# New order tables for five engines, and two groups named in three waits, in a retention and mixture-of-experts kernel

## The chip, the cores and the metric

The kernel runs on the 8 cores of one Trainium2 chip, 4 on each of two dies. Every core works on its own 256 of the 2,048 tokens; no core waits for another. The time is device microseconds (us) of the slowest core, so a run is as long as its worst core.

## What is computed

All numbers are float32. `xn` is the normalised input; the output is the input plus a two-layer retention network of `xn` plus a mixture of eight experts (two of them per token) and two shared units. Cut to what matters:

```python
xn = layernorm(x)                                    # 2048 tokens x 128
for i in range(2):                                   # retention
    q, k, v, xo = split(layer_norm(h, ln1) @ proj_w[i] + proj_b[i], 4)   # 16 heads of 8
    scores = einsum('bhld,bhmd->bhlm', q, k) * decay  # decay[l, m] = gamma_h ** (l - m), causal
    ret = einsum('bhlm,bhmd->bhld', scores, v)
    h = h + (ret * silu(xo)) @ reto_w[i] + reto_b[i]
    h = h + gelu(layer_norm(h, ln2) @ ffn1_w[i] + ffn1_b[i]) @ ffn2_w[i] + ffn2_b[i]
experts = sum(cw[:, e] * ((silu(xn @ w1[e].T + b1[e]) * (xn @ w3[e].T + b3[e])) @ w2[e].T + b2[e]) for e in range(8))
out = x + layer_norm(h, lnf) + experts + shared(xn)
```

## The kernel before

Retention runs over earlier tokens, so each core computes layer 0 for all 2,048 tokens in four blocks of 512, in the order 0, 1, 3, 2 (`ORDER`; block 3, `LAST`, holds the core's own tokens), and layer 1 for its own 256. Within a block attention works on chunks of 64 tokens; what comes from earlier chunks goes through a state.

The work is cut into named steps. `q.1.0` is the query projection of block 1 in layer 0, `score.1.0.1` the scores of the second half of that block, `up.3.1` one half of the first two products of unit 3 (units 0 to 7 are the experts, 8 and 9 the shared ones). The main chain of a block is: `stats`, `var`, `norm` (normalise, on VectorE and GpSimd), `spread` (transpose on TensorE, gain and bias on ScalarE), `q` `k` `v` `x` (projections), `turn_k` (k transposed back), `kv` (state), `score`, `pv`, `inter`, `gated`, `reto`, then `squares`, `rstd`, `norm`, `spread`, `ffn1`, `ffn2`. `own` and `gate` feed the experts, `up` and `down` are an expert's products, `choose` and `cw_turn` make the routing weights, `base` puts the normalised input in place of `x`. `centre_w` and `centre_rows` prepare weights.

There is no loop over blocks. Five tables, written out as text (`PE`, `ACT_STEPS`, `DVE`, `POOL`, `SP`, from line 75 on), give the order in which each engine takes its steps; a step stands in the table of each engine that has a part in it. In `PE` the digits behind a slash are the PSUM banks of the step. A product may go into a bank only when the earlier user of that bank was taken out of it by ScalarE or VectorE (`wait_free`), and an engine does its steps strictly in its table's order, so a step that waits holds all behind it.

`SP` is the order of SyncE, which issues transfers only. A fixed list comes first (blocks of x, the first layer's weights, the decays, unit 0 and the large table of constants), then the table: `unit.u` loads the 384 KB of one unit into a ring of five (from `unit.5` on it waits until `down` of the unit five before it is done, line 448); `wgt.1.0` and `wgt.1.1` load layer 1's weights (256 and 576 KB); `q.t.l` copies the queries into a layout by heads in four transfers of 64 KB (line 470), which `score` needs; `v.t.l` does the like for v in two transfers, which `v_turn` and then `pv` need.

Lines that the prediction's steps touch: L994 (`spread` on PE), L1003 (`q`, `k`, `x`), L1011 (`v`), L1038 (`turn_k`), L1074 (`score`), L470 (queries by heads), L448 (units), L751 and L752 (`centre_rows`), L783 (`norm` at entry), L815 (`v` on VectorE), L833 (`turn_k` on VectorE). `Products.made` returns, for several steps, the count of the last of them in PE's order:

```python
    def made(self, *steps):
        return max(self.ready.at(step) for step in steps)
```

Of the kernel before, what the change touches and what calls it, by code (L numbers as in the profile page):

```python
# [72 lines left out]


PE = """
    warm.0 warm.1 warm.2 warm.3 warm.4 spread.0.0/0 q.0.0/1 spread.1.0/2 k.0.0/3 spread.3.0/4 v.0.0/5 v.1.0/6
    turn_k.0.0/0 q.1.0/1 score.0.0.0/2435 k.1.0/6 x.0.0/0 score.0.0.1/5214 kv.0.0/63 pv.0.0.0 x.1.0/0 v.3.0/5 own/4
    spread.2.0/2 pv.0.0.1 score.1.0.1/1362 k.3.0/4 q.3.0/0 gate/5 turn_k.1.0/2 q.2.0/1 up.0.0/3 inter.0.0
    score.1.0.0/6501 k.2.0/4 up.0.1/2 reto.0.0/1 kv.1.0/65 pv.1.0.0 turn_k.2.0/0 v.2.0/3 x.3.0/4 pv.1.0.1
    score.3.0.0/1256 up.1.1/4 up.1.0/0 inter.1.0 score.3.0.1/1625 cw_turn/4 down.0/0 reto.1.0/3 up.2.0/5 pv.3.0.0  # L80
    acc/4 turn_k.3.0/3 up.2.1/1 x.2.0/6 spread.0.2/2 kv.2.0/40 pv.3.0.1 kv.3.0/36 ffn1.0.0.1/2 spread.1.2/1
    ffn1.0.0.2/0 up.3.1/4 ffn1.0.0.0/1 ffn1.1.0.0/5 score.2.0.1/2360 inter.3.0 score.2.0.0/1502 ffn1.1.0.1/3
    ffn1.1.0.2/6 reto.3.0/2 ffn1.0.0.3/1 ffn1.1.0.3/5 pv.2.0.0 inter.2.0 ffn2.0.0.0/0 ffn2.0.0.1 ffn2.0.0.2 pv.2.0.1
    ffn2.0.0.3 ffn2.1.0.0/2 reto.2.0/6 spread.3.2/1 ffn2.1.0.1 ffn2.1.0.2 down.1/5 ffn1.3.0.1/3 ffn1.3.0.0/0
    ffn1.3.0.3/6 ffn1.3.0.2/1 ffn2.3.0.0/5 ffn2.1.0.3 ffn2.3.0.1 spread.2.2/0 ffn2.3.0.2 ffn2.3.0.3 ffn1.2.0.1/3
    ffn1.2.0.0/6 ffn1.2.0.2/1 ffn1.2.0.3/2 spread.0.1/0 ffn2.2.0.0/5 ffn2.2.0.1 spread.1.1/3 ffn2.2.0.2 ffn2.2.0.3
    kvtok.1.0/6 kvtok.1.1/1 kvtok.0.0/2 spread.3.1/3 down.2/0 kvtok.0.1/5 q.3.1/6 up.3.0/1 kvtok.3.1/4 up.4.1/3
    spread.2.1/2 kvs.0/5 kvs.1/6 kvtok.3.0/0 k.3.1/1 kvtok.2.1/2 x.3.1/4 kvtok.2.0/6 score.3.1.1/5102 kvs.3/3
    down.3/6 up.5.1/2 kvs.2/3 kv.3.1/45 up.5.0/1 up.4.0/0 pv.3.1.1 inter.3.1 up.6.1/3 reto.3.1/4 down.4/5 up.6.0/0
    up.7.0/2 up.7.1/4 up.8.0/1 down.5/6 spread.3.3/0 up.8.1/3 ffn1.3.1.0/4 up.9.1/0 ffn1.3.1.2/5 ffn1.3.1.1/2  # L90
    ffn1.3.1.3/6 down.6/4 ffn2.3.1.0/2 ffn2.3.1.1 ffn2.3.1.2 ffn2.3.1.3 down.7/5 up.9.0/6 down.8/3 down.9/4
"""
ACT_STEPS = """
    spread.0.0 base.0 q.0.0 spread.1.0 spread.3.0 k.0.0 base.3 v.0.0 score.0.0.0 q.1.0 k.1.0 x.0.0 score.0.0.1
    base.1 spread.2.0 own x.1.0 score.1.0.1 v.3.0 v.1.0 q.3.0 q.2.0 k.3.0 up.0.0 score.1.0.0 gate k.2.0 up.0.1 x.3.0
    squares.0.2 score.3.0.0 up.1.1 up.1.0 score.3.0.1 cw_turn squares.1.2 up.2.0 up.2.1 x.2.0 spread.0.2 v.2.0
    ffn1.0.0.1 ffn1.0.0.2 ffn1.0.0.0 ffn1.1.0.0 score.2.0.1 up.3.1 score.2.0.0 base.2 squares.3.2 ffn1.1.0.2
    ffn1.0.0.3 ffn1.1.0.3 ffn1.1.0.1 squares.0.1 spread.3.2 squares.2.2 ffn1.3.0.0 ffn1.3.0.1 ffn1.3.0.3 ffn1.3.0.2
    squares.1.1 ffn1.2.0.1 ffn1.2.0.0 squares.3.1 ffn1.2.0.2 ffn1.2.0.3 spread.1.1 spread.0.1 squares.2.1 q.3.1
    up.3.0 up.4.1 spread.2.1 k.3.1 score.3.1.1 x.3.1 up.5.1 v.3.1 up.4.0 up.6.1 up.5.0 squares.3.3 up.6.0 up.7.1  # L100
    up.7.0 spread.3.3 up.8.1 ffn1.3.1.0 ffn1.3.1.1 ffn1.3.1.2 ffn1.3.1.3 up.8.0 up.9.1 squares.3.4 up.9.0
"""
DVE = """
    stats.0 stats.1 norm.0.0 stats.3 shift.0 norm.1.0 norm.3.0 stats.2 centre_w.0 shift.3 v.0.0 v.1.0 turn_k.0.0
    shift.1 norm.2.0 score.0.0.0 v_turn.0.0 v_turn.1.0 score.0.0.1 kv.0.0 centre_rows v.3.0 score.1.0.1 gate
    turn_k.1.0 gated.0.0 score.1.0.0 up.0.0 v_turn.3.0 choose reto.0.0 up.0.1 kv.1.0 turn_k.2.0 score.3.0.0 up.1.1
    up.1.0 gated.1.0 v.2.0 norm.0.2 reto.1.0 score.3.0.1 acc down.0 shift.2 turn_k.3.0 norm.1.2 up.2.1 kv.2.0
    spread.1.2 up.2.0 kv.3.0 score.2.0.1 gated.3.0 v_turn.2.0 score.2.0.0 reto.3.0 norm.3.2 gated.2.0 ffn2.0.0.0
    reto.2.0 centre_w.1 down.1 norm.2.2 norm.0.1 ffn2.1.0.0 spread.2.2 ffn2.3.0.0 norm.1.1 norm.3.1 ffn2.2.0.0
    kvtok.1.0 kvtok.1.1 up.3.1 spread.3.1 kvtok.0.0 kvtok.0.1 norm.2.1 down.2 up.3.0 kvtok.3.1 kvs.1 kvs.0 kvtok.3.0  # L110
    kvtok.2.1 up.4.1 kvtok.2.0 v_turn.3.1 kvs.3 score.3.1.1 kvs.2 kv.3.1 up.4.0 gated.3.1 up.5.1 reto.3.1 up.5.0
    down.3 up.6.0 up.6.1 norm.3.3 up.7.1 down.4 up.7.0 down.5 up.8.1 down.6 ffn2.3.1.0 up.8.0 up.9.1 down.7 up.9.0
    down.8 final down.9
"""
POOL = """
    fill.2 fill.3 fill.0 fill.1 var.0 var.1 var.3 x_bias var.2 score.0.0.0 tables q.1.0 score.0.0.1 q.0.0 add.1.0.0
    score.1.0.1 add.3.0.0 score.1.0.0 add.0.0.0 rstd.0.2 score.3.0.0 q.3.0 score.3.0.1 rstd.1.2 score.2.0.1 q.2.0
    score.2.0.0 add.0.0.1 add.2.0.0 rstd.3.2 rstd.0.1 add.3.0.1 rstd.2.2 add.1.0.1 rstd.1.1 rstd.3.1 add.2.0.1
    kvtok.1.1 rstd.2.1 kvtok.0.0 kvtok.0.1 kvtok.1.0 kvtok.3.0 add.3.1.0 kvtok.2.1 kvtok.2.0 kvtok.3.1 q.3.1
    score.3.1.1 rstd.3.3 add.3.1.1 rstd.3.4  # L120
"""
# [1140 lines left out]
```

## Time and profile before

| | us |
|---|---|
| median of 3 runs | 150.05 (149.67 to 151.45) |
| the profiled execution | 149.89 |
| its span, on core 5, the slowest | 148.1 |
| spans of the 8 cores | 144.3 to 148.1 |

| engine on core 5 | busy us | share of the span |
|---|---|---|
| PE (TensorE matmul) | 136.3 | 92% |
| DVE (VectorE) | 99.3 | 67% |
| ACT (ScalarE) | 77.2 | 52% |
| POOL (GpSimd) | 64.7 | 44% |

The span runs from a core's first instruction to its last; the profiled execution is 1.8 us longer than the longest span. A row of the time line gives the start, the length, engine, line and operation, output and inputs, the count of merged instructions, and in brackets the idle time of the engine before the row and what ended it. A float32 matmul shows as two instructions, so a projection of 512 columns is `x2`. PEclk in the page's second part gives the TensorE clock that was granted in each of 40 equal slices, in tenths of full speed; of its two levels, 2.4 GHz is full speed and 1.2 GHz half.

### The profile page before, as it was taken

The page shows a single profiled execution, that of the slowest core. Times are in us where ns is not written, and L with a number is a line of the kernel's source. Part 1 is how long each engine was busy: PE and PEld are TensorE (multiplying, and loading weights), DVE is VectorE, ACT ScalarE, POOL GpSimd, SP SyncE. Part 2 cuts the span into 40 slices and gives each one's busy share as a digit, 9 for nine tenths or more (in the row PEclk, how much of TensorE's full clock was granted, in tenths as well). Part 3 has the DMA queues.
Part 4 walks back from the last instruction along what each step waited for, and adds up shares of the span by engine and source line. Part 5 has one row for each costly group of instructions (what it writes and reads, how often), then busy time and mean ns, then how long its engine had stood idle before and what let it go on. Part 6 is the DMA issues. An engine that isn't in the chain of part 4 may idle for free.

```text
span 148.1 us, 5796 instructions; the slowest of 8 cores (144.3 to 148.1 us)
## 1 busy us (share of the span) xinstructions
PE 136.3 (92%) x2402; PEld 104.9 (71%) x2402; DVE 99.3 (67%) x256; ACT 77.2 (52%) x187; POOL 64.7 (44%) x76
## 2 busy tenths in 40 slices
...
PEclk9999985799999999999999999999999999999999
...
DMA packets 5369, 10.85 MB, mean 73 GB/s; under 512 B 856, under 2 KB 1760, under 8 KB 5344
## 3 DMA queue, kind: packets, MB, share of 16 engines
...
q14 instruction: 6, 0.05, 0.1%
...
## 4 chain that ended last, share of the span: by engine, by line
PE 82%; DMA 8%; DVE 4%; SPq 2%; ACT 1%; issue 1%; DVEq 0%
PE banks L1167 12%; PE banks L1137 11%; PE banks L1128 11%; PE banks L1003 8%; PE banks L1074 8%; PE banks L1095 6%; PE banks L1176 6%; PE banks L1020 5%; DMA res<-in_x 5%; PE banks L1109 4%; DMA q_heads<-qT 3%; PE banks L994 3%; PE banks L1119 3%; PE banks L1060 2%; SPq L470 1%; PE banks L1011 1%
## 5 line engine op out<-in xcount | busy, mean ns | idle before, releaser
L876 DVE TENSOR_TENSOR scores<-banks,decays_s 128x512 f32<-128x512 f32 x27 | 16.9, 683 | 8.9 <-PE banks L1074 8.8
L557 POOL TENSOR_TENSOR scores<-scores,decays_s 128x512 f32<-128x512 f32 x9 | 11.5, 1272 | 23.3 <-ACT scores L588 23.3
L1167 PE MATMUL banks<-xnT,unit_s 128*128 128x256 f32 x80 | 20.0, 383 | 0.0
L526 POOL TENSOR_SCALAR var_eps<-square_sums 128x4 f32<-128x4 f32 (+1 forms) x10 | 1.9, 193 | 38.9 <-ACT unused L624 38.9
L1137 PE MATMUL banks<-layer_s,gelus 128*128 128x128 f32 x144 | 17.6, 276 | 0.0
L1137 PEld LDWEIGHTS banks<-layer_s,gelus 128*128 128x128 f32 x144 | 16.8, 192 | 0.6 <-issue 0.5
L1128 PE MATMUL banks<-rows_n,layer_s 128*128 128x512 f32 (+1 forms) x40 | 17.2, 557 | 0.0
L1003 PE MATMUL banks<-rows_n,layer_s 128*128 128x512 f32 (+1 forms) x30 | 16.0, 631 | 1.0 <-ACT rows_n L588 1.0
L1167 PEld LDWEIGHTS banks<-xnT,unit_s 128*128 128x128 f32 x80 | 14.5, 190 | 3.2 <-issue 1.6
L785 DVE TENSOR_SCALAR norm_tok<-res,rstd 128x128 f32<-128x128 f32 x34 | 11.2, 393 | 7.4 <-POOL rstd L528 7.4
L624 ACT ACTIVATE unused<-res 128x128 f32<-128x128 f32 x36 | 10.7, 298 | 10.4 <-DVE res L894 6.9
L588 ACT ACTIVATE gelus<-banks,small 128x512 f32<-128x512 f32 (+1 forms) x20 | 11.9, 643 | 7.0 <-PE banks L1128 6.9
L1074 PE MATMUL banks<-q_heads,kT 32*64 32x128 f32 x576 | 11.7, 295 | 3.4 <-DMA q_heads<-qT 3.1
L1074 PEld LDWEIGHTS banks<-q_heads,kT 32*64 32x64 f32 x576 | 9.5, 141 | 7.3 <-issue 7.0
L680 ACT ACTIVATE silus<-banks,small 128x256 f32<-128x256 f32 x20 | 9.1, 472 | 10.5 <-PE banks L1167 10.5
L936 DVE SCALAR_TENSOR_TENSOR hidden<-banks,small,silus 128x256 f32<-128x256 f32 x20 | 9.5, 478 | 6.8 <-PE banks L1176 4.6
L540 POOL TENSOR_TENSOR res<-res,small 128x512 f32<-128x512 f32 (+1 forms) x10 | 12.2, 1221 | 3.5 <-DVE small L752 2.1
L588 ACT ACTIVATE rows_n<-banks,small 128x512 f32<-128x512 f32 (+1 forms) x10 | 7.4, 753 | 11.9 <-PE banks L994 11.9
L588 ACT ACTIVATE scores<-banks 128x512 f32<-128x512 f32 x9 | 5.4, 598 | 11.4 <-PE banks L1074 11.4
L1176 PE MATMUL banks<-unit_s,hidden 128*128 128x128 f32 x80 | 10.7, 277 | 0.2 <-issue 0.2
L1128 PEld LDWEIGHTS banks<-rows_n,layer_s 128*128 128x128 f32 x40 | 7.0, 190 | 5.0 <-issue 4.8
L1095 PEld LDWEIGHTS banks<-scores,v_heads 128*32 128x32 f32 x576 | 8.5, 110 | 2.9 <-issue 2.5
(112 smaller groups left out, 259.2 us busy)
## 6 DMA issues: line engine op xcount, KB each, us to landing
...
```

Of the source, the lines that this page charges most:

```text
L540: pool.tensor_tensor(rows, rows, over(col("add_rows")[:, a:a + P], len(chunks_of(l))), ALU.add).then_inc(added_ready.sem, 1)
L557: pool.tensor_tensor(mine, mine, over(decays_s[:, QUADS - 1], 2 * SIDES), ALU.mult).then_inc(masked.sem, 1)
L588: return act.activation(to, source, func, **more).then_inc(made.done[made.bank(step, j)], 1)
L785: ins = dve.tensor_scalar(to, rows, rstd[:, t, w, 0, i:i + 1], None, ALU.mult)
L876: taken(step, r, dve.tensor_tensor(scores[:, score_slot(step), r], p, over(decays_s[:, r], 2 * SIDES), ALU.mult))
L1003: done(pe.matmul(to[:, c], weight(kind, l), normed(("spread", t, w))[:, c], start=True, stop=True))
L1074: ins = pe.matmul(to, kT[quad(r), n, at], q_heads[quad(r), n, half * PAIR:(half + 1) * PAIR, at], start=True, stop=True, skip_group_check= ...
L1095: ins = pe.matmul(ret[quad(r), tokens(2 * g + i, a)], v_heads[:, n, a, 2 * g + i, r, j * QP:(j + 1) * QP], scores[:, slot, r, i * SIDES + ...
L1128: done(pe.matmul(to[:, c], weight("ffn1", l, f), normed(("spread", t, w))[:, c], start=True, stop=True))
L1137: ins = pe.matmul(tile_of(to, i), tile_of(gelus[:, n, f], i), weight("ffn2", l, f), start=(f == 0 and i == first), stop=True, skip_group_c ...
L1167: ins = pe.matmul(to[:, n * OWN:(n + 1) * OWN], unit_s[:, u % UP_RING, a:a + P], xnT[:], start=True, stop=True)
L1176: ins = pe.matmul(tile_of(to, i), tile_of(hidden[:, u % 2, k], i), unit_s[:, u % UP_RING, (4 + k) * P:(5 + k) * P], start=(k == 0), stop=( ...
```

## The change

All five tables are written anew. No step is added or dropped. Two `spread` steps go from VectorE to ScalarE and one the other way. In `SP`, units 3, 2 and 4 no longer stand ahead of the first query transfer; layer 1's first weights do. `unit.7` stands ahead of units 3, 6 and 4, and `unit.5` ahead of `v.3.0`. In all tables the two groups of a block's scores now run in the order 0, 1; before, block 1 and block 2 ran theirs in the order 1, 0. Three waits on "the scores of the block that used this buffer" name both groups instead of group 1.

```diff
 PE = """
-    warm.0 warm.1 warm.2 warm.3 warm.4 spread.0.0/0 q.0.0/1 spread.1.0/2 k.0.0/3 spread.3.0/4 v.0.0/5 v.1.0/6
-    turn_k.0.0/0 q.1.0/1 score.0.0.0/2435 k.1.0/6 x.0.0/0 score.0.0.1/5214 kv.0.0/63 pv.0.0.0 x.1.0/0 v.3.0/5 own/4
...
+    warm.0 warm.1 warm.2 warm.3 warm.4 spread.0.0/0 q.0.0/1 spread.1.0/2 v.0.0/3 k.0.0/4 k.1.0/5 q.1.0/6 x.0.0/0
+    spread.3.0/1 turn_k.0.0/2 score.0.0.0/4356 v.1.0/2 q.3.0/0 spread.2.0/1 turn_k.1.0/4 kv.0.0/63 score.0.0.1/5021
+    kv.1.0/43 v.3.0/6 own/1 k.3.0/5 x.1.0/0 up.0.1/1 q.2.0/2 v.2.0/3 gate/4 pv.0.0.0 score.1.0.0/5103 k.2.0/2
+    up.0.0/6 up.1.1/4 pv.0.0.1 inter.0.0 score.1.0.1/5104 up.1.0/3 reto.0.0/6 pv.1.0.0 score.3.0.0/2541 up.2.1/0
+    x.3.0/6 cw_turn/3 down.0/1 turn_k.3.0/2 acc/5 down.1/3 turn_k.2.0/4 pv.1.0.1 inter.1.0 score.3.0.1/2645 up.2.0/1
+    reto.1.0/0 spread.0.2/5 pv.3.0.0 x.2.0/1 ffn1.0.0.2/0 ffn1.0.0.1/5 kv.2.0/26 pv.3.0.1 ffn1.0.0.3/4 ffn1.0.0.0/3
...
+    ffn2.0.0.2 reto.3.0/6 ffn2.1.0.0/0 ffn2.0.0.3 ffn1.1.0.3/2 ffn1.1.0.2/6 ffn1.1.0.1/5 pv.2.0.0 inter.2.0 pv.2.0.1
+    ffn2.1.0.1 spread.3.2/4 ffn2.1.0.2 reto.2.0/3 ffn2.1.0.3 ffn1.3.0.1/1 ffn1.3.0.2/6 ffn1.3.0.0/5 down.2/2
+    spread.0.1/4 ffn1.3.0.3/3 ffn2.3.0.0/0 ffn2.3.0.1 kvtok.0.1/5 spread.2.2/1 ffn2.3.0.2 ffn2.3.0.3 ffn1.2.0.0/4
+    ffn1.2.0.3/6 kvtok.0.0/3 ffn1.2.0.1/5 up.3.1/1 ffn1.2.0.2/0 spread.1.1/4 ffn2.2.0.0/5 ffn2.2.0.1 ffn2.2.0.2
...
 ACT_STEPS = """
-    spread.0.0 base.0 q.0.0 spread.1.0 spread.3.0 k.0.0 base.3 v.0.0 score.0.0.0 q.1.0 k.1.0 x.0.0 score.0.0.1
...
+    spread.0.0 q.0.0 spread.1.0 k.0.0 k.1.0 q.1.0 x.0.0 spread.3.0 score.0.0.0 q.3.0 spread.2.0 base.3 score.0.0.1
...
 DVE = """
-    stats.0 stats.1 norm.0.0 stats.3 shift.0 norm.1.0 norm.3.0 stats.2 centre_w.0 shift.3 v.0.0 v.1.0 turn_k.0.0
...
+    stats.0 stats.1 norm.0.0 stats.3 norm.1.0 stats.2 norm.3.0 shift.1 centre_w.0 v.0.0 centre_rows norm.2.0
+    turn_k.0.0 shift.3 score.0.0.0 v.1.0 turn_k.1.0 kv.0.0 score.0.0.1 kv.1.0 v_turn.0.0 up.0.1 shift.0 v.2.0 v.3.0
...
 POOL = """
-    fill.2 fill.3 fill.0 fill.1 var.0 var.1 var.3 x_bias var.2 score.0.0.0 tables q.1.0 score.0.0.1 q.0.0 add.1.0.0
...
+    fill.1 fill.0 fill.3 fill.2 var.0 var.1 var.3 var.2 x_bias tables q.0.0 score.0.0.0 score.0.0.1 q.1.0 add.0.0.0
...
 SP = """
-    unit.3 unit.2 unit.4 q.0.0 unit.1 v.0.0 v.1.0 q.1.0 v.3.0 q.3.0 unit.5 q.2.0 wgt.1.1 v.2.0 unit.6 wgt.1.0 q.3.1
-    v.3.1 unit.7 unit.8 unit.9
+    wgt.1.0 q.0.0 q.1.0 unit.1 v.1.0 v.0.0 unit.2 q.3.0 v.2.0 unit.5 v.3.0 q.2.0 unit.7 unit.3 wgt.1.1 unit.6 unit.4
+    q.3.1 unit.8 v.3.1 unit.9
 """
...
-                        wait_made(sp, ("score", *user, 1))
+                        wait_made(sp, ("score", *user, 0), ("score", *user, 1))
...
-                        wait_made(act, ("score", *user, 1), ("turn_k", *user))
+                        wait_made(act, ("score", *user, 0), ("score", *user, 1), ("turn_k", *user))
...
-                        wait_made(dve, ("score", *user, 1), ("turn_k", *user))
+                        wait_made(dve, ("score", *user, 0), ("score", *user, 1), ("turn_k", *user))
```

## Rows read from the trace of the kernel before

**Rows 1.** The page, second part: granted TensorE clock of core 5, 40 slices.
```profile
PEclk9999985799999999999999999999999999999999
```

**Rows 2.** Spans and mean granted clock of all cores.
```profile
core 0: 146.1 us, clock 0.988
core 1: 145.0 us, clock 0.974
core 2: 147.5 us, clock 0.977
core 3: 144.3 us, clock 0.976
core 4: 145.3 us, clock 0.988
core 5: 148.1 us, clock 0.975
core 6: 145.0 us, clock 0.997
core 7: 147.0 us, clock 0.977
```

**Rows 3.** Time line of PE: `score.0.0.0` on cores 0, 1, 2, 4, 5, 6, 7.
```profile
22.68 1.20 PE L1074 MATMUL banks<-q_heads,kT 32*64 32x128 f32 x64 [1.45 <-DMA q_heads<-qT]
...
21.59 1.21 PE L1074 MATMUL banks<-q_heads,kT 32*64 32x128 f32 x64
...
22.59 1.82 PE L1074 MATMUL banks<-q_heads,kT 32*64 32x128 f32 x64 [2.10 <-DMA q_heads<-qT]
...
21.67 1.20 PE L1074 MATMUL banks<-q_heads,kT 32*64 32x128 f32 x64 [1.01 <-DMA q_heads<-qT]
...
22.10 2.01 PE L1074 MATMUL banks<-q_heads,kT 32*64 32x128 f32 x64 [3.14 <-DMA q_heads<-qT]
...
21.74 1.20 PE L1074 MATMUL banks<-q_heads,kT 32*64 32x128 f32 x64 [2.56 <-DMA q_heads<-qT]
...
21.90 2.02 PE L1074 MATMUL banks<-q_heads,kT 32*64 32x128 f32 x64 [2.50 <-DMA q_heads<-qT]
```

**Rows 4.** Time line of PE: `k.1.0` and `x.0.0` on cores 2, 5, 6.
```profile
24.34 2.93 PE L1003 MATMUL banks<-rows_n,layer_s 128*128 128x512 f32 x4
...
24.05 3.78 PE L1003 MATMUL banks<-rows_n,layer_s 128*128 128x512 f32 x4
...
22.87 1.98 PE L1003 MATMUL banks<-rows_n,layer_s 128*128 128x512 f32 x4
```

**Rows 5.** Time line of PE: `spread.0.0` and `q.0.0` on core 1.
```profile
11.56 1.08 PE L994 MATMUL banks<-small,norm_tok 128*128 128x128 f32 x4 [4.17 <-DVE norm_tok L783]
13.61 2.05 PE L1003 MATMUL banks<-rows_n,layer_s 128*128 128x512 f32 x2 [0.96 <-ACT rows_n L588]
```

**Rows 6.** Time line of SP on core 5: units 3, 2, 4, then `q.0.0`.
```profile
5.70 2.22 SPq L448 DMA_DIRECT2D unit_s<-in_units  x3
15.16 2.61 SPq L470 DMA_DIRECT2D q_heads<-qT  x4
```

**Rows 7.** Transfers into one tile, issue to landing: `q_heads`, then `unit_s`.
```profile
DMA to landing us min/median/max: 1.7/2.2/4.8
...
DMA to landing us min/median/max: 3.0/5.0/13.8
```

**Rows 8.** Time line of DVE on core 5: `v.0.0` with `v.1.0`, `turn_k.0.0`, `norm.2.0`, `centre_rows`.
```profile
18.77 1.27 DVE L815 TENSOR_TENSOR v_tok<-banks,small 128x512 f32<-128x512 f32 x2
19.96 0.67 DVE L833 TENSOR_TENSOR k_tok<-banks,small 128x512 f32<-128x512 f32 x1
...
20.63 1.10 DVE L783 TENSOR_SCALAR norm_tok<-res,mean_var,rstd 128x128 f32<-128x128 f32 x4
...
32.80 0.65 DVE L751 TENSOR_REDUCE added_sums<-small 128x4 f32<-128x512 f32 x1
33.49 0.69 DVE L752 SCALAR_TENSOR_TENSOR small<-added_sums,small 128x512 f32<-128x512 f32 x1
```

More of the change, by code:

```diff
@@ L81 @@
[L81 to L90, printed above, removed]
@@ new lines @@
+    spread.0.1/4 ffn1.3.0.3/3 ffn2.3.0.0/0 ffn2.3.0.1 kvtok.0.1/5 spread.2.2/1 ffn2.3.0.2 ffn2.3.0.3 ffn1.2.0.0/4
+    ffn1.2.0.3/6 kvtok.0.0/3 ffn1.2.0.1/5 up.3.1/1 ffn1.2.0.2/0 spread.1.1/4 ffn2.2.0.0/5 ffn2.2.0.1 ffn2.2.0.2
+    ffn2.2.0.3 kvtok.1.1/3 spread.3.1/0 up.3.0/6 kvtok.1.0/4 up.4.0/5 q.3.1/3 kvtok.3.0/0 kvtok.3.1/2 kvs.0/4
+    kvs.1/6 k.3.1/1 spread.2.1/3 down.3/0 up.4.1/4 kvtok.2.0/1 kvtok.2.1/5 kvs.3/3 score.3.1.1/2604 up.5.0/1
+    up.6.1/3 up.7.0/5 kvs.2/4 kv.3.1/26 up.5.1/0 x.3.1/4 pv.3.1.1 inter.3.1 up.6.0/2 reto.3.1/6 down.4/0 down.5/4
@@ L92 @@
+    up.7.1/1 up.8.1/6 spread.3.3/3 up.8.0/0 ffn1.3.1.0/2 ffn1.3.1.2/4 ffn1.3.1.1/3 down.6/1 up.9.1/5 ffn1.3.1.3/2
+    ffn2.3.1.0/6 ffn2.3.1.1 ffn2.3.1.2 ffn2.3.1.3 down.7/3 up.9.0/0 down.8/4 down.9/1
 """
 ACT_STEPS = """
-    spread.0.0 base.0 q.0.0 spread.1.0 spread.3.0 k.0.0 base.3 v.0.0 score.0.0.0 q.1.0 k.1.0 x.0.0 score.0.0.1
-    base.1 spread.2.0 own x.1.0 score.1.0.1 v.3.0 v.1.0 q.3.0 q.2.0 k.3.0 up.0.0 score.1.0.0 gate k.2.0 up.0.1 x.3.0
-    squares.0.2 score.3.0.0 up.1.1 up.1.0 score.3.0.1 cw_turn squares.1.2 up.2.0 up.2.1 x.2.0 spread.0.2 v.2.0
@@ L97 @@
[L97 to L101, printed above, removed]
+    spread.0.0 q.0.0 spread.1.0 k.0.0 k.1.0 q.1.0 x.0.0 spread.3.0 score.0.0.0 q.3.0 spread.2.0 base.3 score.0.0.1
@@ new lines @@
+    own v.0.0 k.3.0 up.0.1 v.1.0 x.1.0 q.2.0 base.0 up.1.1 up.0.0 score.1.0.0 base.1 k.2.0 score.1.0.1 up.1.0 gate
+    score.3.0.0 squares.0.2 cw_turn v.3.0 up.2.1 x.3.0 score.3.0.1 up.2.0 spread.0.2 squares.1.2 x.2.0 ffn1.0.0.1
+    ffn1.0.0.2 ffn1.0.0.3 ffn1.0.0.0 score.2.0.0 spread.1.2 base.2 v.2.0 ffn1.1.0.0 score.2.0.1 squares.3.2
+    squares.0.1 ffn1.1.0.2 ffn1.1.0.1 ffn1.1.0.3 spread.3.2 squares.2.2 ffn1.3.0.0 ffn1.3.0.1 squares.1.1 ffn1.3.0.2
+    ffn1.3.0.3 spread.2.2 ffn1.2.0.0 squares.3.1 ffn1.2.0.1 ffn1.2.0.2 ffn1.2.0.3 spread.1.1 up.3.1 squares.2.1
@@ L102 @@
+    up.3.0 up.4.0 q.3.1 k.3.1 spread.2.1 up.4.1 score.3.1.1 v.3.1 up.5.1 up.5.0 x.3.1 up.6.1 squares.3.3 up.6.0
+    up.7.0 up.7.1 spread.3.3 up.8.1 up.8.0 ffn1.3.1.0 ffn1.3.1.1 ffn1.3.1.2 ffn1.3.1.3 up.9.1 squares.3.4 up.9.0
 """
 DVE = """
-    stats.0 stats.1 norm.0.0 stats.3 shift.0 norm.1.0 norm.3.0 stats.2 centre_w.0 shift.3 v.0.0 v.1.0 turn_k.0.0
-    shift.1 norm.2.0 score.0.0.0 v_turn.0.0 v_turn.1.0 score.0.0.1 kv.0.0 centre_rows v.3.0 score.1.0.1 gate
-    turn_k.1.0 gated.0.0 score.1.0.0 up.0.0 v_turn.3.0 choose reto.0.0 up.0.1 kv.1.0 turn_k.2.0 score.3.0.0 up.1.1
@@ L107 @@
[L107 to L111, printed above, removed]
```

23 lines of the change are left out of this document (13 added, 10 removed).

## The prediction

> **What bounds the kernel now.** I read four views, in this order. First the busy shares of the page: TensorE is busy for 92% of core 5's span, and the other engines have slack, so time can only be won where TensorE stands idle or runs at half clock. Second the granted clock by slices [rows 1]: on core 5 it is below full in the sixth to eighth of 40 slices (3.7 us each) alone, so all that can be won lies in the first 30 us or so. Third the spans of all cores [rows 2], since the slowest one counts. The worst is core 5 with 148.1 us, but core 2 (147.5), core 7 (147.0) and core 0 (146.1) stand close behind, and a gain on core 5 alone would be worth 0.6 us. Fourth the time line of TensorE on each core at the first scores, `score.0.0.0` [rows 3]. Six of the seven cores shown wait there, for the transfer of the queries by heads: 1.45, 2.10, 1.01, 3.14, 2.56 and 2.50 us on cores 0, 2, 4, 5, 6 and 7. Core 1 doesn't wait.
>
> On cores 2, 5 and 7 the wait is followed by work at 1.2 GHz: the same scores take 1.82, 2.01 and 2.02 us, where cores 0, 4 and 6 take 1.20 [rows 3], and the four matmul instructions behind them take 2.93 us on core 2 and 3.78 on core 5 against 1.98 on core 6 [rows 4]. So the half clock adds (1.82 - 1.20) + (2.93 - 1.98) = 1.57 us on core 2 and 0.81 + 1.80 = 2.61 on core 5. Core 1 has its half clock earlier, at 11.6 us, behind a wait of 4.17 us for the first normalised rows: `q.0.0` takes 2.05 us [rows 5], where two of the four instructions on core 6 take about 1 [rows 4]. TensorE is late there by itself, the queries arrive meanwhile, and so core 1 shows no wait.
>
> Why the queries are late: three units of 384 KB are issued ahead of them in the same queue, in 2.2 us from 5.70 on [rows 6]. The query transfers are issued from 15.16 to 17.77 and the last lands 4.8 us behind its issue, the longest of all query transfers, whose median is 2.2 [rows 6, 7].
>
> **The change part by part.**
>
> *The three waits that name both groups: 0.* No instruction is added. `made` takes the count of whichever named step comes last in PE's order, and in the new table that is group 1 in every block, so the number waited for is the one that naming group 1 alone would give. No row has a price for it, and it needs none: the code leaves neither a gain nor a loss.
>
> *SP: units 3, 2 and 4 go from ahead of `q.0.0`, `wgt.1.0` comes.* 1,152 KB leave the queue ahead of the queries and 256 KB enter. The last query transfer starts at about 17.2 (22.0 less 4.8). Its landing lies between 2.2 us behind that (the median, with little ahead of it: 19.4) and 4.8 (no gain: 22.0) [rows 7]. I take 2.2, as less than a quarter of the bytes ahead stays. What moves behind is needed late: unit 2 first for `up.2.1`, almost 30 steps further on, and units 3 and 4 in the second half.
>
> *PE: more work ahead of the first scores.* `k.1.0` and `x.0.0` move ahead of them, `v.1.0` behind. That is one projection more, 0.99 us by half of core 6's row [rows 4]. Core 5 was through its old work at 22.10 - 3.14 = 18.96, so it now comes to the scores at about 19.9, and the queries are there at 19.4. The whole wait goes, since the work put into it is work that stood behind it before. So each core gains its own wait, and cores 2 and 5 the half clock that came of it:
>
> core 0: 146.1 - 1.45 = 144.65; core 1: 145.0; core 2: 147.5 - 2.10 - 1.57 = 143.8; core 3: at most 144.3; core 4: 145.3 - 1.01 = 144.3; core 5: 148.1 - 3.14 - 2.61 = 142.35; core 6: 145.0 - 2.56 = 142.45; core 7: at most 147.0 - 2.50 = 144.5 [rows 2, 3].
>
> *ACT: `base.0` behind `q.0.0`.* It stood between `spread.0.0` and `q.0.0` on ScalarE. An earlier `q.0.0` brings the queries earlier, but they are there at 19.4 and TensorE comes at 19.9, so I count 0. It would only be worth something if the transfers landed late, and then no more than what they are late.
>
> *DVE: `centre_rows` and `norm.2.0` ahead of `turn_k.0.0`: a new wait.* Up to `v.0.0` VectorE has the same work as before in another order, so `v.0.0` starts at about 18.8 [rows 8]. Behind it come 0.63 for itself (half of 1.27), 0.65 + 0.69 for `centre_rows`, 1.10 for `norm.2.0` and 0.67 for `turn_k.0.0` [rows 8]: 22.5. TensorE is through `score.0.0.0` at 19.9 + 1.2 = 21.1, and next is `v.1.0`, which goes into bank 2, and that is the bank of `turn_k.0.0`. So it waits for about 1.4 us on a core at full clock: core 5 comes to 143.75 and core 6 to 143.85. All of PE's table is queued behind it. Core 1 reaches the same place late, its scores having started at 21.59 [rows 3] plus the added projection, 22.6, so it ends them at 23.8 and doesn't wait. The new wait falls on cores that have room and costs the slowest nothing. It would cost where a core at full clock gets to 145.0.
>
> *Transfers behind held ones.* SP waits at `unit.5` for `down.0` with `v.3.0` behind it, and at `unit.7` for `down.2` with units 3, 6 and 4 behind it. For the first, ten or so steps of TensorE lie between `down.0` and `pv.3.0.0`, its user. For the second, between `down.2` and `up.3.1`, the first user of unit 3, there are twelve steps, ten of them of the size of a projection: 10 x 0.99 = 9.9 us. A unit lands 5.0 us after its issue in the median, 3.0 to 13.8 in all [rows 7]. I take 5.0, as by then no load of the first 10 us is queued; below 9.9 the cover holds and the cost is 0, at 13.8 it is 3.9.
>
> *Sum.* The slowest core is then core 1 with 145.0, 3.1 us less than 148.1. The profiled execution was 149.89, 1.79 over its longest span; that makes 146.8. The median of the runs shown is 150.05, 0.16 above the profiled one: 146.9, which is 2.1% less than 150.05.
>
> *A rule against the row.* Core 6 waited for 2.56 us and kept its full clock, core 2 lost it behind 2.10, core 0 kept it behind 1.45 [rows 3]. So a wait makes a drop possible and doesn't settle it. The Trainium skill, page "TensorE: Matmul & The Clock Gate", section "A second HAM failure mode: psum-queue depth-cycling", says that short idles between groups of matmuls that cycle through PSUM banks are enough to make the clock go up and down. By that rule the new wait for bank 2 would cost its 1.4 us and another drop beside; by core 0's row it costs the 1.4 alone. The row decides here, for a wait of the same length in nearly the same place.
>
> **The rivals.**
>
> *The clock falls again behind the new wait.* For it: cores 2, 5 and 7 dropped behind waits of 2.1 to 3.1. Against it: cores 0 and 4 did not behind 1.0 and 1.45 [rows 3]. It would add core 5's 2.61 to 143.85, so 146.5 for the slowest and 148.4 in all.
>
> *The change doesn't do what it says.* The queries land as late as before, because the rest of the first loads is what holds them. For it: the landing time of the units goes to 13.8 us [rows 7], so the queue is full for long. Against it: the bytes directly ahead fall to less than a quarter. Then the time is that of before, 150.
>
> *Slower: SP held at `unit.7`.* Unit 3 can't be issued before `down.2`. If its load took the longest time seen, 13.8, in place of 5.0, TensorE would stand still at `up.3.1` for 3.9 us and probably lose its clock too: 145.0 + 3.9 + 1.79 + 0.16 = 150.9, and 153.5 with a drop of 2.61. It decides from a landing of 13.0 us on, where it eats the gain of 3.1. Against it: 13.8 was measured behind the whole set of first loads, and here four units and one set of weights are issued together with units 7 and 3 at their head.
>
> *More than forecast: the early half clock goes too.* With five projections in a row from 13 us on, core 1 could get its clock back sooner. It would then end like the others, 143.9, and the time is 145.8. Against it: the drop on core 1 comes behind a wait of 4.17 us [rows 5] that ends with the first normalised rows, and nothing ahead of those changes.
>
> **How the numbers follow.** Forecast 0.60, for 146.0 to 147.9: that is the sum with its slowest core between 144.1 and 146.0, as the place of the early drop and the landing of x differ by core (spans of 144.3 to 146.1 where there was little wait). Clock falls again 0.20, no effect 0.06, slower 0.05, more 0.09. Within 2% is about what a measurement can tell from no change, here 147.05 to 153.05. The forecast's own middle lies just below that edge, so of its 0.60 I give 0.37 to faster and 0.23 to the same; faster 0.46 with the rival that brings more, same 0.50 with the two that bring less or nothing, slower 0.04, the part of that rival with a drop. The range 145.4 to 149.2 leaves out the slower case, the one without effect and the lowest part of the better one.
>
> **What would show it.** Right: no wait for queries ahead of `score.0.0.0` on any core, more of the first projections ahead of it, PEclk at full from about 20 us on, cores that waited most now ending first, and a longest span near 145 on a core with an early half clock. Wrong: a wait of more than 0.5 us for queries (the transfer step fails), of more than 2 at `v.1.0`, a second stretch at half clock behind it, or an idle TensorE at `up.3.1` or `pv.3.0.0`. It would be wrong altogether if TensorE showed new idle time past 40 us, where I count none.

## The result, and the profile after

The changed kernel takes 151.24 us in the median, the kernel before 150.1 on the same chip: a ratio of 1.0068 (95% interval 1.0036 to 1.0099). That is less than 2%, on the slow side, and the time lies 2.0 us above the upper end of the forecast's range. The profiled execution took 153.09 us, 1.79 over its slowest core; it is one of the slow ones of this kernel, so sizes of single cores are read from it and not the median's, and the runs of 151.92 and 150.98 us further down, which are not slow ones, show the same stop.

Spans and granted clock of all cores of the kernel after, which answer to [rows 2]:

```profile
core 0: 151.3 us, clock 0.966
core 1: 146.0 us, clock 0.988
core 2: 148.3 us, clock 0.977
core 3: 145.7 us, clock 0.988
core 4: 148.5 us, clock 0.977
core 5: 145.6 us, clock 0.988
core 6: 148.2 us, clock 0.977
core 7: 144.9 us, clock 0.998
```

Cores 5 and 7, two of the latest before, now end before all others, as forecast for the cores that had waited most; core 6, which belongs to them, does not. Cores 0, 2, 4 and 6 end 4.2 to 6.7 us later than the spans forecast for them. The first scores and the product behind them, in the time line of PE, core 0 and then core 7 (they answer to [rows 3]):

```profile
21.21 1.21 PE L1074 MATMUL banks<-q_heads,kT 32*64 32x128 f32 x64
22.84 1.16 PE L1011 MATMUL banks<-layer_s,rows_n 128*128 128x128 f32 x8 [0.42 <-DVE k_tok L833]
...
18.64 1.21 PE L1074 MATMUL banks<-q_heads,kT 32*64 32x128 f32 x64
21.83 1.16 PE L1011 MATMUL banks<-layer_s,rows_n 128*128 128x128 f32 x8 [1.98 <-DVE k_tok L833]
```

The wait for the queries is gone, on the other six cores as well, and the scores run at full clock. The new wait for bank 2 is there (L1011 is `v.1.0`): 0.33 to 0.56 us on six cores, 1.98 on core 7, none on core 2. So far the steps on the queries and on bank 2 go as forecast. The page of core 0 shows where it stops doing so: the granted clock by slices of 3.8 us, and the queue that brings instructions (packets, MB, share of 16 engines).

```profile
PEclk9996899999999995599999999999999999999999
...
q8 instruction: 19, 0.31, 0.9%
```

Beside a dip in slices 4 and 5, the early half clock, there is one in slices 16 and 17, near 60 us. [rows 1] has none there. The time line of PE there, core 0 and then core 7:

```profile
53.46 0.83 PE L1109 MATMUL banks<-q_decayed,state 32*32 32x64 f32 x37
57.53 1.07 PE L1109 MATMUL banks<-q_decayed,state 32*32 32x64 f32 x27 [3.23 <-issue]
58.53 2.01 PE L1074 MATMUL banks<-q_heads,kT 32*64 32x128 f32 x64
...
52.95 0.83 PE L1109 MATMUL banks<-q_decayed,state 32*32 32x64 f32 x37
54.27 0.72 PE L1109 MATMUL banks<-q_decayed,state 32*32 32x64 f32 x27 [0.49 <-issue]
54.92 1.21 PE L1074 MATMUL banks<-q_heads,kT 32*64 32x128 f32 x64
```

In the middle of `inter.1.0`, behind 37 of its 64 matmuls, TensorE stands still, and the releaser is "issue": no semaphore that the profile shows. The code has no wait there either, as `inter` waits only ahead of its first matmul. It is the same place on all eight cores, for 3.23, 1.04, 2.41, 0.77, 1.86, 0.77, 1.59 and 0.49 us on cores 0 to 7, 1.52 in the mean. Behind it cores 0, 4 and 6 go to 1.2 GHz: on core 0 the 64 scores take 2.01 us instead of 1.21. From the resumption to the end core 0 takes 151.3 - 57.53 = 93.8 us and core 7, at full clock, 144.9 - 54.27 = 90.6, so the half clock adds some 3.1 us to the stop's 3.23. Core 2 kept its clock behind 2.41 us, core 6 lost it behind 1.59.

Just ahead of it the transfers come close together. The time line of SP on core 0, and then the transfers of the same core by queue, for 46 to 54 us and for 54 to 56 (packets, MB, share of 16 engines):

```profile
49.93 0.33 SPq L448 DMA_DIRECT2D unit_s<-in_units  x1
50.37 1.10 SPq L479 DMA_DIRECT2D v_turned<-v_tok  x2
51.56 2.46 SPq L470 DMA_DIRECT2D q_heads<-qT  x4
```

```profile
q1 hardware_dynamic: 269, 0.61, 37.4%
...
q1 hardware_dynamic: 206, 0.28, 71.0%
q8 instruction: 1, 0.02, 4.3%
```

`unit.5` has waited for `down.0`; with it `v.3.0` and `q.2.0`, held behind it in the queue, go out at once: 384 + 256 + 256 = 896 KB. For 8 us no packet of the instruction queue is seen; the next one comes behind 54 us. Nineteen such packets of 16 KB make up the run. The page counts 2,402 matmuls and as many weight loads on TensorE and at most 255 instructions on any other engine, so I take the queue for TensorE's; by this estimate a packet brings some 250 of them. The late packet on every core (us):

| core | 0 | 1 | 2 | 3 | 4 | 5 | 6 | 7 |
|---|---|---|---|---|---|---|---|---|
| packet starts | 54.78 | 52.96 | 55.11 | 53.00 | 53.74 | 52.60 | 53.67 | 51.67 |
| packet ends | 56.14 | 53.87 | 56.41 | 53.91 | 55.09 | 53.61 | 54.87 | 52.89 |
| TensorE goes on | 57.53 | 55.34 | 57.64 | 55.26 | 56.41 | 54.93 | 56.19 | 54.27 |
| later by | 1.39 | 1.47 | 1.23 | 1.35 | 1.32 | 1.32 | 1.32 | 1.38 |

The packets end up to 3.5 us apart, and TensorE goes on 1.23 to 1.47 us behind the end of its own. So the packet dates the resumption, and a stop differs from core to core as the packet does. In the runs below the distance is 1.14 to 1.70 us at every stop of this kind.

The Trainium skill, page "Runtime: NRT & Kernel Launch", section "Instruction fetch mechanics", says that instructions are streamed in blocks of 16 KiB by a DMA queue of their own and that the cost of a new block is mostly hidden. The packets agree with the first half. The second held in the trace of before, whose longest stop of this kind past 40 us is 0.34 us, and doesn't hold here.

### The profile page after: what moved, and what is told of

It is laid out like the page before. It is cut to its first block, busy times and chain, and to the rows that moved or that the text cites. A ratio compares the mean times of both kernels' runs of the same rounds, so it can differ in the third digit from the quotient of the medians.

```text
span 151.3 us, 5794 instructions; the slowest of 8 cores (144.9 to 151.3 us)
## 1 busy us (share of the span) xinstructions
PE 138.0 (91%) x2402; PEld 107.3 (71%) x2402; DVE 97.6 (65%) x255; ACT 75.0 (50%) x186; POOL 64.7 (43%) x76
## 4 chain that ended last, share of the span: by engine, by line
PE 76%; DVE 12%; issue 5%; DMA 5%; SPq 1%; DVEq 0%
PE banks L1137 11%; PE banks L1128 10%; PE banks L1167 10%; PE banks L1074 7%; PE banks L1095 6%; PE banks L1176 5%; PE banks L1003 5%; DMA res<-in_x 5%; PE banks L1020 5%; PE banks L1109 4%; DVE norm_tok L783 3%; PE banks L1119 3%; PE banks L994 3%; PE banks L1011 2%; DVE stats L758 2%
## 5 line engine op out<-in xcount | busy, mean ns | idle before, releaser
L1167 PE MATMUL banks<-xnT,unit_s 128*128 128x256 f32 x80 | 21.5, 401 | 0.0
L1128 PE MATMUL banks<-rows_n,layer_s 128*128 128x512 f32 (+1 forms) x40 | 17.4, 555 | 0.0
L588 ACT ACTIVATE rows_n<-banks,small 128x512 f32<-128x512 f32 (+1 forms) x11 | 8.3, 757 | 15.4 <-PE banks L994 15.4
L1003 PE MATMUL banks<-rows_n,layer_s 128*128 128x512 f32 (+1 forms) x30 | 14.8, 599 | 1.2 <-ACT rows_n L588 1.0
L994 PEld LDWEIGHTS banks<-small,norm_tok 128*128 128x128 f32 x50 | 6.5, 150 | 7.1 <-issue 6.2
L994 PE MATMUL banks<-small,norm_tok 128*128 128x128 f32 x50 | 8.1, 286 | 3.2 <-DVE norm_tok L783 3.2
L569 POOL TENSOR_TENSOR k_group<-kv_tok,small 128x256 f32<-128x256 f32 x8 | 5.7, 727 | 11.9 <-DVE kv_tok L906 11.9
```

The source lines that it names most:

```text
L588: return act.activation(to, source, func, **more).then_inc(made.done[made.bank(step, j)], 1)
L994: ins = pe.transpose(tile_of(to, i), tile_of(norm_tok[:, norm_slot(t, w)], i), col("ident"))
L1003: done(pe.matmul(to[:, c], weight(kind, l), normed(("spread", t, w))[:, c], start=True, stop=True))
L1128: done(pe.matmul(to[:, c], weight("ffn1", l, f), normed(("spread", t, w))[:, c], start=True, stop=True))
L1167: ins = pe.matmul(to[:, n * OWN:(n + 1) * OWN], unit_s[:, u % UP_RING, a:a + P], xnT[:], start=True, stop=True)
```

## The experiments

**Theory A:** the packet with TensorE's next instructions queues behind the burst of data on the same transfer engines, and TensorE runs out of instructions. **Theory B:** the new order itself issues short matmuls faster than instructions come, whatever the transfers. A second question was what the two early parts of the change are worth by themselves.

**`unit.5` out of the burst.** SP's order alone:

```diff
-    ... unit.2 q.3.0 v.2.0 unit.5 v.3.0 q.2.0 unit.7 unit.3 wgt.1.1 unit.6 unit.4
+    ... unit.2 q.3.0 v.2.0 v.3.0 q.2.0 unit.7 unit.3 wgt.1.1 unit.6 unit.4 unit.5
```

> The changed kernel with one word of SP's table moved: unit.5 goes from ahead of v.3.0 to behind unit.4, so its 384 KB are issued behind down.2 and not at about 50 us. Theory A (the stall inside inter.1.0 at about 54 us is TensorE out of instructions, because the fetch of the next ones shares the transfer engines with unit.5, v.3.0 and q.2.0, which were issued back to back from 49.9 on): v.3.0 and q.2.0 go out at about 44 us, the stall of 0.5 to 3.2 us per core falls to 0.3 or less on every core, no half clock behind it, slowest span 145 to 146.5, time 147 to 148.3, 2 to 2.5% less than the changed kernel. Theory B (the fetch is late because pv.1.0.1, inter.1.0 and score.3.0.1 use up instructions faster than they are brought, whatever else moves): the stall stays at the same place with 0.5 us or more on all cores and the time stays within 1% of the changed kernel.

148.28 us, ratio to before 0.991 (0.9862 to 0.9957); spans 143.5 to 147.0, the longest above the 146.5 expected. The time line of PE on core 0, then its transfers for 46 to 50 and 50 to 52 us:

```profile
52.45 1.23 PE L1109 MATMUL banks<-q_decayed,state 32*32 32x64 f32 x64
```

```profile
q1 hardware_dynamic: 280, 0.41, 33.5%
...
q8 instruction: 1, 0.02, 3.8%
```

`v.3.0` and `q.2.0` now go from 42 to 50 us, the instruction packet follows them, from 50.4 to 51.6 us, and `inter.1.0` runs through, on all cores with no gap of 0.3 us. The reserve is small even here: the packet ends 0.7 to 1.2 us ahead of the start of `inter.1.0`. The order of TensorE is that of the changed kernel, so Theory B falls. What still stands out is the other wait. The time line of PE on core 5, the slowest with 147.0, then that of DVE:

```profile
18.63 1.21 PE L1074 MATMUL banks<-q_heads,kT 32*64 32x128 f32 x64
23.03 1.82 PE L1011 MATMUL banks<-layer_s,rows_n 128*128 128x128 f32 x8 [3.20 <-DVE k_tok L833]
24.65 1.91 PE L1003 MATMUL banks<-rows_n,layer_s 128*128 128x512 f32 x2
```

```profile
19.05 3.33 DVE L783 TENSOR_SCALAR norm_tok<-res,mean_var,rstd 128x128 f32<-128x128 f32 x4
22.30 0.68 DVE L833 TENSOR_TENSOR k_tok<-banks,small 128x512 f32<-128x512 f32 x1
```

`norm.2.0` takes 3.33 us where [rows 8] have 1.10, so `turn_k.0.0` is late, the wait ahead of `v.1.0` is 3.20 us, and the clock falls behind it, as the first rival had it. Core 7 lost its clock behind 1.98 us at the same place; cores 0 and 2 kept theirs behind 1.99.

**`unit.5` behind the other two.** The changed kernel, but `unit.5` stands directly behind `q.2.0`:

```diff
-    ... v.2.0 unit.5 v.3.0 q.2.0 unit.7 ...
+    ... v.2.0 v.3.0 q.2.0 unit.5 unit.7 ...
```

> The changed kernel with unit.5 put behind v.3.0 and q.2.0 in SP's table: it is still issued when down.0 is done, at about 50 us, but alone, since the other two have gone out before. Theory A with the sum of the three as cause: the burst at 50 us is 384 KB in place of 896, the stall shrinks to less than half (0 to 1.3 us per core), time about 148 to 149.5. Theory A with unit.5 itself as cause: the stall stays at 0.5 to 3 us. Theory B: the same 0.5 to 3.2 us, time as the changed kernel.

149.19 us, ratio 0.9975 (0.9925 to 1.0025). Its 384 KB now go alone at 50 us, and on core 0:

```profile
54.80 0.71 PE L1109 MATMUL banks<-q_decayed,state 32*32 32x64 f32 x27 [0.49 <-issue]
```

The stop is 0.49 us on six cores, 0.77 on core 2 and 0.22 on core 5, 0.49 in the mean, at the same matmul: a third of the burst's stop, and no core loses its clock behind it.

**The units ahead of the queries again.** The other way round: the burst stays, the early part of the SP change is taken back.

```diff
-    wgt.1.0 q.0.0 q.1.0 unit.1 v.1.0 v.0.0 unit.2 q.3.0 v.2.0 unit.5 v.3.0 q.2.0 unit.7 unit.3 wgt.1.1 unit.6 unit.4
+    unit.3 unit.2 unit.4 wgt.1.0 q.0.0 q.1.0 unit.1 v.1.0 v.0.0 q.3.0 v.2.0 unit.5 v.3.0 q.2.0 unit.7 wgt.1.1 unit.6
```

> The changed kernel with units 3, 2 and 4 loaded ahead of wgt.1.0 and q.0.0 again, and nothing else. By the forecast's first step the queries by heads land 3 to 4 us later, at about 23 us, TensorE waits ahead of score.0.0.0 for 1 to 3.5 us on every core and drops to half clock behind it on some; the stall at 54 us stays. Slowest spans 1.5 to 3 us longer than those of the changed kernel, time 152.5 to 154.5. The rival, that the place of the units in the queue is worth nothing, expects no wait for queries and 150.5 to 151.5.

152.36 us, ratio 1.0163 (1.0082 to 1.0245). The wait for the queries is back on five cores, 1.12, 0.87, 3.37, 0.47 and 1.95 us on cores 0, 3, 4, 5 and 6, and the stop stays, 1.3 us in the mean. Cores 4 and 6:

```profile
22.73 1.20 PE L1074 MATMUL banks<-q_heads,kT 32*64 32x128 f32 x64 [3.37 <-DMA q_heads<-qT]
...
57.87 0.71 PE L1109 MATMUL banks<-q_decayed,state 32*32 32x64 f32 x27 [2.41 <-issue]
```

So the transfer step of the prediction holds: the three units held the queries up, and moving them is worth about 1% by the ratios (1.0163 against 1.0068) with the stop in both. Their intervals overlap a little, so that size is not settled.

**The waits name group 1 alone.**

```diff
-                        wait_made(sp, ("score", *user, 0), ("score", *user, 1))
+                        wait_made(sp, ("score", *user, 1))
```

(and the same in the other two places)

> The changed kernel with the three waits naming group 1 alone again, all tables as changed. The counts waited for are the same, so every theory expects the time of the changed kernel, 150.3 to 151.5; it serves as that kernel's repeat on this chip. If the named groups did cost something, it would be shorter by more than 0.5%.

150.51 us, ratio 1.004 (0.999 to 1.0091), an interval that overlaps the changed kernel's. Every instruction and every number waited for is the same, so this is a second sample of the changed kernel: the stop is 0.49 to 2.41 us, 1.6 in the mean.

**A burst put into the kernel before.** TensorE's order is that of before; only the second layer's weights move to a stretch of short matmuls.

```diff
-    ... q.3.0 unit.5 q.2.0 wgt.1.1 v.2.0 unit.6 wgt.1.0 q.3.1
+    ... q.3.0 unit.5 q.2.0 v.2.0 wgt.1.1 wgt.1.0 unit.6 q.3.1
                 elif step[0] == "wgt":
+                    if step == ("wgt", 1, 1):
+                        wait_made(sp, ("ffn1", 0, 0, 2))
                     load_weights(*step[1:])
```

> The kernel before, whose order of work on TensorE stays as it is: only the two loads of the second layer's weights (576 and 256 KB), which nothing needs before 80 us, are put behind v.2.0 and ahead of unit.6, and the first of them waits for ffn1.0.0.2 on TensorE (done at 66.0 us on core 0, 68.1 on core 5), so that 832 KB cross from about 67.5 us on. In the trace of before a 16 KB packet of the instruction queue starts at 68.5 us on core 0 with no other transfer beside it, and TensorE has no stop over 0.34 us behind it. Theory A (the instruction packets queue behind the data on the same transfer engines): the packet comes 2 us or more later, and TensorE stops inside score.2.0.1, inter.3.0 or score.2.0.0 (L1074, L1109, about 70 to 73 us on core 0) with the releaser issue, for 1 to 2.5 us on all eight cores. Theory B (the new order itself issues short products faster than instructions can come, whatever the transfers): no stop with the releaser issue over 0.4 us, as before.

153.01 us in the middle of three executions, against 149.35. The kernel before, time line of PE on core 7 (its longest stop of the kind), then its transfers on core 0 for 65 to 69 us, which are the instruction packet and one packet of another instruction queue (q14):

```profile
72.27 0.27 PE L1109 MATMUL banks<-q_decayed,state 32*32 32x64 f32 x2 [0.34 <-issue]
```

```profile
q8 instruction: 1, 0.02, 1.5%
```

The same with the weights moved (the lines of the file are two further on): PE on cores 0 and 3, then the transfers on core 0 for 65 to 69 and for 69 to 72 us:

```profile
71.63 0.27 PE L1111 MATMUL banks<-q_decayed,state 32*32 32x64 f32 x2 [1.29 <-issue]
...
71.97 0.27 PE L1111 MATMUL banks<-q_decayed,state 32*32 32x64 f32 x2 [2.08 <-issue]
```

```profile
q1 hardware_dynamic: 231, 0.77, 61.5%
...
q1 hardware_dynamic: 57, 0.09, 7.6%
q8 instruction: 1, 0.02, 1.9%
```

The stop is made where there was none to speak of: 1.28 to 2.08 us on all eight cores, at one matmul, 1.58 in the mean. The packet comes behind the weights, later by less than the 2 us that I had put down: behind 69 us on core 0, against 68 to 69 before, and this core was 0.7 us ahead by then (scores from 67.98 on, before from 68.69), so by some 1.4 us. On cores 1, 2, 4, 5 and 6 the clock falls behind the stop, too. TensorE's order is that of before, so this settles Theory A against B: the transfers make the packet late, and the late packet makes the stop.

**More bytes inside the burst.** `wgt.1.1` (576 KB) directly behind `unit.5`:

```diff
-    ... v.2.0 unit.5 v.3.0 q.2.0 unit.7 unit.3 wgt.1.1 unit.6 unit.4
+    ... v.2.0 unit.5 wgt.1.1 v.3.0 q.2.0 unit.7 unit.3 unit.6 unit.4
```

> The changed kernel with wgt.1.1 (576 KB) moved in SP's order to between unit.5 and v.3.0, so that the burst of 896 KB at 50 us becomes 1472 KB, of which 576 KB more lie ahead of the time at which the instruction packet is due (51.4 us on core 0 if it kept its distance to the packet before). Theory A: the packet comes about 2 us later than in the changed kernel (576 KB at the 266 GB/s of its row of 52 to 54 us), and the stop in inter.1.0 grows from 0.5 to 3.2 us (mean of the eight cores 1.5) to 2.5 to 5 us, on every core; the half clock follows on most. Theory B: the stop stays as it is, mean 1.5 us.

A miss. The stop doesn't grow, 0.49 to 2.41 us, 1.21 in the mean (150.98 us in one execution). Instead a second gap comes 5 us later on cores 1 and 3, here core 1, PE and then DVE:

```profile
54.03 0.72 PE L1109 MATMUL banks<-q_decayed,state 32*32 32x64 f32 x27 [0.77 <-issue]
...
59.49 1.15 PE L1095 MATMUL banks<-scores,v_heads 128*32 128x64 f32 x64 [1.22 <-issue]
...
56.70 2.59 DVE L353 COPY v_heads<-v_turned 64x256 f32<-64x256 f32 x2 [0.44 <-issue]
```

The second gap is marked "issue" as well, but it is another thing. The step is `pv.3.0.0`, whose code waits for `v_turn.3.0` on VectorE; those copies start when `v.3.0` has landed, now behind 576 KB more, and end at 59.29 us, 0.2 us before the step starts (on core 3 at 62.02, and it starts at 62.23). The last instruction packet had ended 3.0 us before. This is the idle TensorE at `pv.3.0.0` that the prediction had named as a sign. So the sum of the bytes doesn't set the length of the first stop. Two further runs ask what does.

**The burst without `unit.5`.** `unit.5` goes to the end, as in the first experiment, but `v.3.0` waits for `down.0` in its place:

```diff
                     made.wait_taken(sp, step if l == 0 else ("kvtok", LAST, 1))
+                    if step == ("v", 3, 0):
+                        wait_made(sp, ("down", 0))
```

> As the version with unit.5 behind unit.4, but v.3.0 waits for down.0, as unit.5 did: v.3.0 and q.2.0 (512 KB) cross at the same time as in the changed kernel, without the 384 KB of unit.5 ahead of them. Theory A: the packet due at 51.4 us queues behind 256 KB at most instead of 640 KB, so the stop in inter.1.0 is about 1 us shorter on the mean of the cores, 0.3 to 0.8 us against 1.5. If the late v.3.0 and q.2.0 themselves made the stop, it stays at 1.5 us. If only unit.5's transfer did, it is 0.

148.36 us in one execution. The stop is 0.22, 0.49, 0.49 and 0.22 us on cores 0, 2, 4 and 7 and under 0.3 on the others, so 0.2 in the mean: less than I expected. The late `v.3.0` and `q.2.0` don't make it by themselves, and `unit.5` alone makes 0.49; together they make 1.52, more than the sum, each from one execution.

**`wgt.1.1` ahead of `unit.5`.** The same 1472 KB as two runs above, with `wgt.1.1` first:

```diff
-    ... v.2.0 unit.5 v.3.0 q.2.0 unit.7 unit.3 wgt.1.1 unit.6 unit.4
+    ... v.2.0 wgt.1.1 unit.5 v.3.0 q.2.0 unit.7 unit.3 unit.6 unit.4
+                    if step == ("wgt", 1, 1):
+                        wait_made(sp, ("down", 0))
```

> The changed kernel with wgt.1.1 (576 KB) put directly ahead of unit.5 and waiting for down.0, as unit.5 does: the burst has the same 1472 KB as with wgt.1.1 behind unit.5, but all of wgt.1.1 is handed over before the instruction packet is due. If the packet waits for what was handed over before it, 960 KB instead of 384 to 640 stand ahead, so it comes about 2 us later and the stop in inter.1.0 has a mean of 2.5 to 4 us. If the bytes don't count and only the many small packets of v.3.0 and q.2.0 do, the mean stays at 1 to 1.6 us (it was 1.5 in the changed kernel and 1.2 with wgt.1.1 behind unit.5).

154.32 us in one execution. Cores 1 and 2, PE:

```profile
58.61 0.71 PE L1111 MATMUL banks<-q_decayed,state 32*32 32x64 f32 x27 [3.51 <-issue]
...
59.56 1.07 PE L1111 MATMUL banks<-q_decayed,state 32*32 32x64 f32 x27 [3.78 <-issue]
```

The stops are 1.04 to 3.78 us, 2.34 in the mean: longer than with the same bytes in the other order (1.21), a little under the 2.5 to 4 that I expected. The reason that I gave for it doesn't hold, though: in both orders SP hands over the same 960 KB, `unit.5` and `wgt.1.1`, within 0.9 us (on core 0 from 50.81 to 51.61 there and from 49.99 to 50.80 here), ahead of the time at which the packet starts when nothing delays it (1.6 to 2.1 us ahead of `inter.1.0` in the first experiment). So neither the sum of the bytes nor what was handed over ahead of the packet sets the length by itself. The cores of one run differ because their packets come at different times (they end from 54.20 to 58.17 us here); what in the burst holds a packet up, and for how long, these runs don't show.

**`turn_k.0.0` ahead of `norm.2.0`.** The first experiment's kernel, and in VectorE's order:

```diff
-    ... centre_rows norm.2.0 turn_k.0.0 shift.3
+    ... centre_rows turn_k.0.0 norm.2.0 shift.3
```

> As the version with unit.5 behind unit.4, and VectorE does turn_k.0.0 ahead of norm.2.0 instead of behind it. In that version's trace the wait for bank 2 ahead of v.1.0 was 1.99 us on cores 0 and 2, 3.20 on core 5 and 1.98 on core 7, and behind it cores 5 and 7 fell to half clock from about 23 us; those two were the slowest, 147.0 and 146.1 us. If the wait is what that version still loses: no wait over 0.5 us ahead of v.1.0, no half clock between 20 and 30 us, spans 143 to 145.6 us, and a time of 146 to 147.5 us (ratio to before 0.975 to 0.985). If norm.2.0 coming 0.7 us later only moves the wait to spread.2.0, the gain is under 0.5 us and the ratio stays at 0.99.

147.68 us, ratio 0.9898 (0.9851 to 0.9946); spans 143.5 to 145.9. The time line of DVE on core 5, then its windows (us; busy times of PE, PEld, DVE, ACT, POOL; then the granted clock, the DMA share and GB/s):

```profile
22.27 0.69 DVE L833 TENSOR_TENSOR k_tok<-banks,small 128x512 f32<-128x512 f32 x1 [2.44 <-PE banks L1038]
22.88 1.11 DVE L783 TENSOR_SCALAR norm_tok<-res,mean_var,rstd 128x128 f32<-128x128 f32 x4
```

```profile
12.00:14.00 2.00, 1.04 (x2) 0.50 (x2) 1.97 (x13) 0.78 (x1) 1.52 (x3) 0.50 0.98 313
...
22.00:24.00 2.00, 2.00 (x73) 1.67 (x71) 1.73 (x7) 1.99 (x4) 0.00 (x0) 1.00 0.29 105
```

The wait ahead of `v.1.0` and the half clock behind it are gone on every core, and the slowest span falls from 147.0 to 145.9. On core 0, the only one at full clock up to there, 0.89 us of wait come back at `spread.2.0`, for the later `norm.2.0`. `norm.2.0` takes 1.11 us here, where GpSimd is idle beside it, and 3.33 where GpSimd's `q.0.0` (`q_decayed`, 1.26 us) and its first scores ran beside it; that the two hinder each other is a guess from this. The ratio is that of the first experiment all the same, so the gain over it, 0.6 us by the medians, is not shown. What is still seen is the early half clock, on seven of eight cores (core 5 from 11 to 18 us); core 0, which keeps its clock, ends at 143.9. That this clock is what is lost is not shown: cores 3 and 7, with some 3.4 us of it, end at 143.7 and 143.5.

**Two more warm steps.** The same kernel, and at the head of TensorE's order:

```diff
-    warm.0 warm.1 warm.2 warm.3 warm.4 spread.0.0/0
+    warm.0 warm.1 warm.2 warm.3 warm.4 warm.5 warm.6 spread.0.0/0
```

> As the version with unit.5 behind unit.4 and turn_k.0.0 ahead of norm.2.0, with two more warm steps (7 instead of 5; ten records of them took 6.0 us, so two more end at about 9.9 us instead of 7.5). In that version's trace TensorE waited 2.0 to 3.7 us for norm_tok ahead of spread.0.0, up to 11.2 us, and on seven of eight cores the clock was 0.50 from about 12 to 18 us; core 0, which kept it, had a span of 143.9 us. If this early half clock is what that version still loses: the wait falls to 0.5 to 1.7 us, the clock stays at 1.00 on most cores, the slowest span is 143.5 to 145 us, and the ratio to before falls from 0.990 to 0.975 to 0.983. If it is lost again further back, 0.985 to 0.99.

148.02 us, ratio 0.9877 (0.9837 to 0.9918). A miss: the clock falls on all eight cores, even on core 3, which waited for 1.04 us only (PE, then a window, with the granted clock third from the end):

```profile
10.96 0.63 PE L994 MATMUL banks<-small,norm_tok 128*128 128x128 f32 x4 [1.04 <-DVE norm_tok L783]
12.55 1.86 PE L1003 MATMUL banks<-rows_n,layer_s 128*128 128x512 f32 x2 [0.96 <-ACT rows_n L588]
```

```profile
14.00:16.00 2.00, 2.00 (x10) 1.79 (x9) 1.93 (x13) 1.38 (x2) 1.52 (x3) 0.50 0.80 272
```

The ratio is in the range of the expectation's second case, but the clock is lost at the same early place and not further back. Shortening that wait doesn't keep the clock. What does stays open.

## Why the prediction was wrong

*The failed step* is "Transfers behind held ones". It put the load of `unit.5` and of the two behind it at 0, because their users are far off: and neither `pv.3.0.0` nor `up.3.1` waits in the trace of after. What it left out is a user that stands in no table, the stream of TensorE's own instructions, which crosses the same engines. The stop costs 0.49 to 3.23 us and, on three cores, the clock behind it. The text had named the sign ("new idle time past 40 us"), but with no mechanism and no chance for it, so the range ended at 149.2. The burst alone isn't enough: in before `unit.5`, `q.2.0`, `wgt.1.1` and `v.2.0`, 1,472 KB, are issued from 55 to 61 us on core 0 while TensorE is mostly at projections and experts' products, and no stop comes of it. Shown are the late packet and what it costs; what in the burst delays it stays open.

What it cost in this one execution: taking each core's stop off its span, and the 3.1, 1.5 and 1.4 us of half clock off cores 0, 4 and 6 (from the resumption to the end against core 7's 90.6), leaves 144.9, 145.0, 145.9, 144.9, 145.1, 144.8, 145.2 and 144.4. The slowest is 145.9, and with 1.79 and 0.16 that is 147.8, inside the range. Moving `unit.5` out of the burst measured 148.28.

*Three waits, 0:* right; undoing them leaves every instruction as it is.

*SP, queries by 19.4:* right. The query transfers land 1.9 to 2.6 us behind their issue, where 2.2 was put down; the scores start with no wait on any core, as early as 18.64 on core 7, and taking the step back brings up to 3.37 us of it.

*PE, the whole wait goes:* right for the wait. The table of spans was off for cores 5 and 6: it took over each core's early half clock from the one execution, where these two had none, and in the execution after all but core 7 have it, core 2 the longest. Without the stop cores 5 and 6 end at 144.8 and 145.2 instead of 143.75 and 143.85, and core 2 at 145.9 instead of 143.8; that is the 0.9 us between 145.0 and 145.9.

*DVE, a new wait of about 1.4:* there, and mis-sized in both directions, since its terms move: 0.33 to 0.56 us where TensorE was late, 1.98 on core 7 and 3.20 in the first experiment where it was not, because `norm.2.0` took 2.4 to 3.3 us and not 1.10. In the changed kernel it takes 0.42 us on the slowest core, core 0, where the forecast had nothing.

*The clock behind that wait:* the sentence that weighed the Trainium skill's page "TensorE: Matmul & The Clock Gate" against core 0's row decided for the row, and in the changed kernel no core loses its clock there. With `unit.5` moved, cores 5 and 7 do, behind 3.20 and 1.98 us, and cores 0 and 2 don't, behind 1.99. So both happen, and the rival had its weight. The page tells of idles that come back from group to group, and this is a single wait.

*SP held at `unit.7`:* didn't happen. The kernel did get a stall out of a load held in SP's queue, but out of the other one, and not through its user.
